# Two-block vision tower: who makes the tripled feature copies of the second attention, where weight rests are made, and how the last normed residual is formed

## The edit

Four things are changed.

- In the second attention VectorE makes the first of the three tripled copies (thrice_hi), ahead of its key copies; ScalarE makes the other two and loads its Exp table after them and not before.
- In the first attention the rests of the second and third part of the attention weights are no longer made before the attention's VectorE work: the second part's is made after the first rotary product, the third part's after the queries. TensorE waits for two parts before the values, and for the third before the output projection.
- GpSimd adds the second attention's bias to h after the values are done and no longer ahead of the rest keys.
- The last residual is one ScalarE pass in place, h = h * (1 + rstd) + shift; tile y and GpSimd's addition are gone. shift and 1 + rstd are made by VectorE after feature_lo(3) and no longer before it.

```diff
--- before.py
+++ after.py
@@ -224,7 +224,6 @@
         (start_rows,) = placed(r_work, ("start_rows", [P, TILES, EMBED], F32))
         (a0_raw,) = placed(r_att_raw, ("a0_raw", [P, ATT0_N], F32))
         (a1_raw,) = placed(r_att_raw, ("a1_raw", [P, ATT1_N], F32))
-        (y,) = placed(r_att_raw, ("y", [P, TILES, EMBED], F32))
         (a0,) = placed(r_att_w, ("a0", [P, 2, ATT0_N], F32R))
         (a1,) = placed(r_att_w, ("a1", [P, 2, ATT1_N], F32R))
         f0, f0_raw, f1, f1_raw = [], [], [], []
@@ -540,7 +539,6 @@
             pair_up_rests(0)
             pair_down_rests(0)
             power(2)
-            bias_rows(2, cut(cl, LATE_AT, "bproj1"))
             keys_rest()
             pool.wait_ge(down0_done, CHUNKS0 * 4)
             pair_up_rounded(1)
@@ -549,15 +547,13 @@
             pair_up_rests(1)
             pair_down_rests(1)
             pool.wait_ge(A[1]["v_done"], IMAGES // 2)
+            bias_rows(2, cut(cl, LATE_AT, "bproj1"))
             pair_up_rounded(2)
             pair_down_rounded(2)
             pair_up_rests(2)
             pair_down_rests(2)
             power(3)
 
-            pool.wait_ge(y_ready, TILES)
-            pool.wait_ge(gt_lo, 2)
-            pool.tensor_tensor(h[:], h[:], y[:], ALU.add).then_inc(h_biased, 1)
             for p in range(RING, PAIRS + 1):
                 if p < PAIRS:
                     pool.wait_ge(lin_done, UNITS * (p - RING + 1))
@@ -666,7 +662,7 @@
                     queries_keys(u, 0)
                     queries_keys(u, 1).then_inc(s["qk_done"], 1)
                 if layer == 0:
-                    pe.wait_ge(att_lo_ready, 3)
+                    pe.wait_ge(att_lo_ready, 2)
                     make_values(0)
                 for hf in range(2):
                     for u in range(first_q, units):
@@ -760,6 +756,8 @@
                 stay_busy(BUSY_BEFORE_OUTPUTS, 6)
                 turn_outputs(2)
                 turn_outputs(3)
+                if layer == 0:
+                    pe.wait_ge(att_lo_ready, 3)
                 rows_product(w, (2 * chunk, 2 * chunk + EMBED), s["ot_lo"], s["proj_done"])
 
             def gates(stage, name, experts):
@@ -977,10 +975,13 @@
 
             def attention(layer):
                 s = A[layer]
-                load_table(ACT.Exp)
+                if layer == 0:
+                    load_table(ACT.Exp)
                 act.wait_ge(x_lo_ready, 4 * (2 * layer + 1))
-                for k in range(3):
+                for k in range(layer, 3):
                     copy(*three_times(k)).then_inc(s["x_thrice"], 1)
+                if layer:
+                    load_table(ACT.Exp)
                 for hf in range(2):
                     images, cols = slice(hf * HALF_IMAGES, (hf + 1) * HALF_IMAGES), slice(hf * HALF, (hf + 1) * HALF)
                     act.wait_ge(s["k_ready"], 1)
@@ -1068,9 +1069,9 @@
                 act.activation(n[:, t, :], n[:, t, :], ACT.Copy, scale=factor[:, t:t + 1]).then_inc(n_scaled, 1)
             feature_hi(3)
             keep_rows(1, EXPERTS1)
-            act.wait_ge(shift_ready, 1)
+            act.wait_ge(shift_ready, 2)
             for t in range(TILES):
-                act.activation(y[:, t, :], h[:, t, :], ACT.Identity, bias=shift[:, t:t + 1], scale=rstd[:, t:t + 1]).then_inc(y_ready, 1)
+                act.activation(h[:, t, :], h[:, t, :], ACT.Identity, bias=shift[:, t:t + 1], scale=spread2[:, t:t + 1]).then_inc(y_ready, 1)
             act.wait_ge(lin_b1_ready, 1)
             act.wait_ge(lin_done, 1)
 
@@ -1227,11 +1228,6 @@
                 scaled(4)
                 row(3)
                 row(4)
-                if stage == 3:
-
-                    dve.wait_ge(rstd_ready, len(PARTS) * (stage + 1))
-                    dve.scalar_tensor_tensor(out=shift[:], in0=mean, scalar=-1.0, in1=rstd[:], op0=mult, op1=mult).then_inc(shift_ready, 1)
-
             def feature_lo(stage):
                 for k, (bank, lo, hi) in enumerate(TURNED):
                     dve.wait_ge(x_hi_ready, 4 * stage + k + 1)
@@ -1285,6 +1281,8 @@
                                 out=halves(dst[:]), in0=ps[:, 3 + 2 * k:5 + 2 * k, 0:HALF],
                                 scalar=ce[:, EARLY_AT["bqk"][0] + u:EARLY_AT["bqk"][0] + u + 1], in1=table,
                                 op0=add, op1=mult).then_inc(s["qk_read"], 1)
+                            if u == 0:
+                                att0_rests(1)
                         dve.wait_ge(s["qk_read"], 2 * p + 2)
 
                     dve.wait_ge(blank_ready, 9)
@@ -1311,7 +1309,10 @@
                         for b, g, e in ((hf * 8, 2, 3), (hf * 8 + 6, 1, 2)):
                             tt(diagonal(qz_a, b, g, e), place(turn1[:], b, g, e), place(turn2[:], b, g, e), add
                                ).then_inc(s["q_ready"], 1)
+                    att0_rests(2)
                 else:
+                    dve.wait_ge(x_hi_ready, 4 * 3)
+                    dve.tensor_copy(*three_times(0)).then_inc(s["x_thrice"], 1)
                     dve.wait_ge(s["qk_done"], 1)
                     dve.tensor_copy(halves(k_a[:]), ps[:, 3:5, 0:HALF]).then_inc(s["k_ready"], 1)
                     dve.wait_ge(s["qk_done"], 2)
@@ -1418,8 +1419,6 @@
 
             norm(0, add_start)
             feature_lo(0)
-            att0_rests(1)
-            att0_rests(2)
             attention(0)
 
 
@@ -1514,6 +1513,9 @@
 
             norm(3, add_output(1))
             feature_lo(3)
+            dve.wait_ge(rstd_ready, len(PARTS) * 4)
+            dve.scalar_tensor_tensor(out=shift[:], in0=moments[:, :, 0], scalar=-1.0, in1=rstd[:], op0=mult, op1=mult).then_inc(shift_ready, 1)
+            dve.tensor_scalar(spread2[:], rstd[:], 1.0, None, add).then_inc(shift_ready, 1)
             b1 = cut(cl, LATE_AT, "pair_b1")
 
             dve.tensor_scalar(lin_b1[:], b1, 1.0, None, add).then_inc(lin_b1_ready, 1)
@@ -1605,7 +1607,7 @@
             for hf, cols in enumerate(parts):
                 dve.wait_ge(last_hi, hf + 1)
                 tt(hid1_lo[:, slot, cols], hid1[:, 1, cols], hid1_hi[:, slot, cols].bitcast(F32), sub).then_inc(last_lo, 1)
-            dve.wait_ge(h_biased, 3)
+            dve.wait_ge(y_ready, TILES)
             for k in range(3):
                 if k < 2:
                     dve.wait_ge(sums_done, 2 + k + 1)
```

## What the kernel has to compute

```python
h = _L0_tok_ref(x, W_proj, b_proj)
h = jnp.concatenate([broadcast(cls_tok), h], axis=1)
h = h + _L0_attn_ref(_layernorm(h), ...)     # 12 heads of 16, rotary q and k
h = h + _L0_ffn_ref(_layernorm(h), ...)      # 4 experts of 768, the best one per token
h = h + _L1_attn_ref(_layernorm(h), ...)     # local window of 13, no rotary
h = h + _L1_ffn_ref(_layernorm(h), ...)      # 16 experts of 192, top 4
# _L1_ffn_ref returns its own input plus the expert sum:
#   t = x * rsqrt(mean(x*x) + EPS) * scale;  ...;  return x + out
```

## Baseline

| what | value |
|---|---|
| time, median of 3 runs | 327.93 us (327.54 to 329.45) |
| profiled execution, its own time | 329.41 us |
| profiled execution, span | 327.6 us |
| TensorE matmul busy | 311.4 us (95%) |
| VectorE busy | 224.0 us (68%) |
| ScalarE busy | 157.4 us (48%) |
| GpSimd busy | 121.0 us (37%) |
| granted TensorE clock, slice 155.6 to 163.8 us | 7 tenths; 9 or more in all others |
| chain that ended last, by engine | TensorE 76%, VectorE 11%, ScalarE 7%, issue 2% |

### One profiled run, no edit

One profiled execution on the slowest core, in us unless ns is written; L12 is line 12 of the kernel. 1 busy time (PEld: TensorE's weight loads), 2 busy tenths in 40 slices (PEclk: granted clock), 3 DMA queues, 4 the chain that ended last, 5 costly groups with the idle time before them and its releaser, 6 DMA issues.

```text
span 327.6 us, 6342 instructions
## 1 busy us (share of the span) xinstructions
PE 311.4 (95%) x2537; PEld 292.3 (89%) x2537; DVE 224.0 (68%) x479; ACT 157.4 (48%) x289; POOL 121.0 (37%) x135
## 2 busy tenths in 40 slices
PE   8989999989999999999799998869999999999995
PEld 7989988869999999997787797859999999999994
DVE  3778956687955875757545678575657777677665
ACT  5529922333222222206922223684685566757571
POOL 5061493735002925005651504034153837532000
PEclk9999999999999999999799999998999999999999
DMA  7999245011026060003217000031256171520001
GB/s 240 419 365 344 91 165 173 3 59 39 2 80 260 11 255 0 2 8 127 71 61 263 5 2 0 0 121 75 71 196 211 55 266 50 217 72 2 0 3 56
DMA packets 9101, 36.38 MB, mean 111 GB/s; under 512 B 928, under 2 KB 1648, under 8 KB 8432
## 3 DMA queue, kind: packets, MB, share of 16 engines
q1 hardware_dynamic: 5536, 21.03, 18.2%
q0 software_dynamic: 3536, 14.95, 12.8%
HBM read 35.52 MB, written 0.45 MB: 110 GB/s over the span
## 4 chain that ended last, share of the span: by engine, by line
PE 76%; DVE 11%; ACT 7%; issue 2%; DMA 1%; POOL 1%; SPq 0%; DVEq 0%; ACTq 0%
PE ps L577 73%; PE ps L710 2%; DMA w_raw<-in_w_embed 1%; DVE hid_lo L1160 1%; ACT gate_bc L966 1%; PE ps L741 1%; DVE hid L1160 1%; DVE prod L1555 1%; DVE stats L1172 1%; DVE n L1202 1%; ACT hid_hi L966 1%; DVE lin L1560 1%; DVE x_rest L1160 1%; POOL rstd L436 1%; DVE h L1160 1%
## 5 line engine op out<-in xcount | busy, mean ns | idle before, releaser
L459 POOL TENSOR_TENSOR f<-f_raw,f 128x386 fp32r<-128x386 f32 (+2 forms) x76 | 77.0, 1043 | 68.0 <-DMA f<-in_ffn 56.3
L577 PE MATMUL ps<-x_hi,f 128*128 128x296 f32 x288 | 65.0, 307 | 3.4 <-ACT act L1105 2.3
L577 PE MATMUL ps<-x_rest,f 128*128 128x296 f32 x288 | 63.0, 300 | 0.0
L1160 DVE TENSOR_TENSOR hid_lo<-hid,hid_hi 128x592 fp32r<-128x592 f32 (+1 forms) x49 | 41.6, 853 | 29.3 <-ACT hid_hi L966 28.5
L577 PE MATMUL ps<-f,hid_hi 128*128 128x192 f32 (+1 forms) x480 | 60.4, 268 | 0.5 <-DVE hid_lo L1160 0.3
L577 PEld LDWEIGHTS ps<-f,hid_hi 128*128 128x128 f32 (+1 forms) x480 | 56.6, 183 | 1.0 <-DVE hid_lo L1160 0.6
L577 PEld LDWEIGHTS ps<-x_hi,f 128*128 128x128 f32 x288 | 46.4, 192 | 4.6 <-issue 3.3
L577 PEld LDWEIGHTS ps<-x_rest,f 128*128 128x128 f32 x288 | 47.2, 190 | 0.0
L577 PE MATMUL ps<-x_lo,f 128*128 128x296 f32 x144 | 43.4, 301 | 0.0
L1060 ACT ACTIVATE hid<-ps,cl 128x592 f32<-128x592 f32 x24 | 18.2, 757 | 49.6 <-PE ps L577 48.7
L966 ACT ACTIVATE gate_bc<-ps 128x296 f32<-128x296 f32 x64 | 24.7, 412 | 23.6 <-PE ps L577 23.4
(11 more groups left out here) (167 smaller groups left out, 534.4 us busy)
## 6 DMA issues: line engine op xcount, KB each, us to landing
f_raw<-in_ffn SPq DMA_DIRECT2D x8, 769.0 KB, 4.2
f<-in_ffn POOLq DMA_DIRECT2D x8, 769.0 KB, 6.1
f_raw<-in_ffn SPq DMA_DIRECT2D x4, 1344.0 KB, 5.9
f<-in_ffn POOLq DMA_DIRECT2D x4, 1344.0 KB, 7.4
f_raw<-in_ffn SPq DMA_DIRECT2D x8, 288.0 KB, 5.6
f<-in_ffn POOLq DMA_DIRECT2D x8, 288.0 KB, 5.9
px_raw<-in_x SPq DMA_DIRECT2D x6, 296.0 KB, 5.4
a_raw<-in_att SPq DMA_DIRECT2D x1, 1152.0 KB, 8.5
```

What stands on the lines that cost most here:

```text
L459: last = pool.tensor_tensor(lo[:, at:to], raw[:, at:to], hi[:, at:to].bitcast(F32), ALU.subtract)
L577: return pe.matmul(o, lhs, rhs, start=start, stop=stop, skip_group_check=True)
L1160: return dve.tensor_tensor(o, a, b, op)
```

## Expected

TensorE, busy 95% of the span, was taken as the bound, so only ending its waits counts: 1.1 + 0.4 + 0.9 + 0.2 = 2.6 us, giving 325.3 us, range 323.6 to 326.9.

## Measured

Run time went down by 1.0%.

| | before | after |
|---|---|---|
| time, median | 327.93 us (7 runs, 327.45 to 329.49) | 325.21 us (7 runs, 323.41 to 325.78) |
| profiled execution, its own time and span | 329.41 us, 327.6 us | 324.96 us, 323.2 us |
| mean granted TensorE clock of the profiled execution | 0.988 | 0.993 |

The ratio is 0.9899, with a 95% interval of 0.9869 to 0.9929: 1% less. 325.3 us was forecast. The two profiled executions are 4.4 us apart and the medians 2.7; the experiments show what lies between.

The account below looks back on a forecast made before the run.

Parts of the forecast that it names:

- The second attention, forecast 1.1 us at the clock of 2.4 GHz: Second attention: with VectorE sharing the tripled copies, the values start near 157.2 us instead of 158.31, a gain of 1.1 us.
- at 600 ns for 592 elements VectorE's copy takes 1.8 us, so the third unit of keys and queries stalls for 1.0 us: Second attention: VectorE's thrice_hi delays its key copy to near 155.5 us, so the unit needing those banks stalls 1.0 us.
- 600 ns: Second attention: time taken for VectorE to copy 592 elements, from which thrice_hi was put at 1.8 us.
- The clock, counted with 0.4 us: Second attention, after the wait: the low granted clock costs about 1.7 us; the usual run may lack it, so 0.4 counted.
- The last norm, forecast 0.9 us: Last norm: VectorE's 0.84 us wait for rstd and 0.17 on shift, moved behind the feature rests, give 0.9 us.
- The first attention, forecast 0.2 us: First attention: the 0.43 us wait for the first rotary product goes, but the tripled copies bind soon after: 0.2 us.
- The GpSimd moves and the missing addition are off the path: GpSimd's moved work and its dropped addition in the last residual: off the path, with no term in the sum.
- The slower case: VectorE's strided copy takes twice as long and third-part rests delay the first attention's softmax: 329.0 us; slower given chance 0.02.

## Afterwards

### Why the prediction was right in its sum, and where its steps were not

The kernel went from 327.93 to 325.21 us, 2.7 us less, where 2.6 were forecast. The main cause is the second attention's three feature copies, of which VectorE now makes one: with this part alone the kernel took 326.07 us against 328.83, and 1.5 us less when executions of the same mean clock are compared. Of these 1.5 us the scores of the second attention, which begin earlier, give 1.1, and the last layer gives 0.3. Beside that TensorE no longer sits idle for 2.1 us, a wait that in about half of the executions of the old kernel went with a stretch at 1.2 GHz behind it. The last norm gives another 1.0 us. Compared at the same mean clock, the whole change is worth 2.5 us.

- **The second attention, forecast 1.1 us at the clock of 2.4 GHz.** The number held for this stage because two errors cancelled, which was luck. The step "at 600 ns for 592 elements VectorE's copy takes 1.8 us, so the third unit of keys and queries stalls for 1.0 us" failed: the copy took 1.08 us, and the unit started 0.05 us after its bank was read. The values came 2.0 us earlier, not 1.1. The step left out was what ScalarE does next: its table load (1.28 us) had moved between its copies and the key tables, and the scores waited 0.89 us for the eighth table. Without the clock's dip the old kernel's scores would have come 6.72 + 4.07 = 10.8 us after the attention's first matmul (an estimate: the values began after 6.72 us, and eight images of them took 4.07 us at 2.4 GHz in the kernel with the table load put back); in the changed kernel they came after 9.71, hence 1.1. With the table load put back ahead of the copies the values came 0.46 us later and the scores 0.50 us earlier. So moving the table load bought nothing that these runs can show; sharing the copies did. The forecast also had no term for the 0.3 us of the last layer: with the copies shared, ScalarE copies the gates out 0.77 us after TensorE begins to turn them and not 1.04, in four profiles of each kind. What makes it quicker there stays open.
- **Why 600 ns misled.** The group's mean mixed two kinds of copy. The instructions of that line, before:

```profile
L1461 DVE CAST hid_hi<-hid x24: 453/470/1262, 75.8 to 142.1; 128x592 fp32r<-128x592 f32 x24
```

  The view gives shortest, median and longest: 470 ns is the rule, and the ones near 1.2 us stand beside a running GpSimd instruction (not each copy beside one is long: two took 0.47 and 0.49 us). In the kernel in which only the copies were changed, GpSimd's bias addition ran beside the first 0.44 us of VectorE's tripled copy, and that took 1.38 us, not 1.08. The Trainium skill, page "VectorE: DVE Perf Modes", section "Mode 2×_2P — use both read ports for one tensor", says that a one-source copy within SBUF can produce two elements per cycle in float32 too. The trace agrees: 592 elements read from SBUF took 0.47 us and the same number read from PSUM 0.78, and the tripled copy's 1184 elements more cost only 0.61 us, where three times the 600 ns had been counted. The Trainium skill, page "Advanced Engine Details and Errata", section "VectorE Performance Modes", says that the second port is shared with GpSimd and that the two block each other. The 1.38 us and the 1.2 us copies fit that, and the two short ones beside GpSimd show that it does not always cost time.
- **The clock, counted with 0.4 us.** The reasoning (the median may not have this dip) was right in kind: the dip comes in some executions and not in others. At 0.990 or less the old kernel took a median of 329.18 us and at 0.993 to 0.995 327.61, so one stretch of low clock is worth 1.6 us. With the copies changed it was almost gone (1 of 26 executions of the three kernels that have them; 19 of 42 of the kernel before). That the idle wait brings it, and not something else that the change moved, is shown by filling the wait with unused matmuls: 0 of 12, against 6 of 16 of the old kernel in the same session. How much of it a median contains depends on how often it happened in that session. Its average share is 0.7 us (19 of 42 times 1.6). But four of the seven executions behind the 327.93 us took 327.45 to 327.93 and the other three 328.95 to 329.49, so by its time that median stands with the executions that had no dip, and it holds little or nothing of the 1.6. The 2.7 us that were measured are therefore close to the 2.5 at the same clock, and that the counted 0.4 us fitted the sum is luck: the last layer's 0.3 stood in its place. The two profiled executions lie 4.4 us apart since the old one had this dip and the new one did not.
- **The last norm, forecast 0.9 us.** VectorE's wait for rstd and the shift behind it stood ahead of the feature rests. Moved behind them, the step from ScalarE's rounded features to VectorE's rests went from 1.57 to 0.54 us. With this alone, executions of the same clock were 0.8 and 1.0 us shorter. The medians over all executions hid it (328.27 against 328.83) because ten of those twelve executions had the low clock.
- **The first attention, forecast 0.2 us.** It gave 0.1 (from the last feature rest to the scores 12.21 us before and 12.13 after).
- **"The GpSimd moves and the missing addition are off the path".** Held: these parts together with the order of the weight rests, alone, gave 328.94 against 328.83 us, with an interval of the ratio from 0.9995 to 1.0045.
- **The slower case** (a copy of twice the length) did not come. It rested on the 1.8 us, which were already too long, and on later scores in the first attention, which came no later.

Still open: why ScalarE copies the gates out 0.3 us sooner once the copies are shared; why the wait for the copies brings the low clock in some executions only; whether the 0.5 us that the scores wait for the table load can be had in the time (the profile says so, the medians of 324.96 and 325.21 us from different sessions can't tell), and why one execution of the changed kernel had a mean clock of 0.989, since it has no profile.

### What to carry to other kernels

When work moves from one engine to another, follow both engines to their next deadline: a copy that ends sooner is worth only what the engine's next product (here the key tables, behind a table load that was put in between) allows. Take the duration of one instruction from shortest and median, not from a group's mean, and look at what GpSimd does beside the long ones. And when times fall into two groups, compare executions at the same granted clock, since a small change can be hidden by how often the low clock came. And when the parts found in one stage add up to less than the runs show, look at the later stages too: here 0.3 us lay in a stage that the shared copies did not touch.

### What the runs showed of the hardware

- After an idle wait of 2.1 us in an otherwise busy stretch, TensorE ran some 3 us at 1.2 GHz, beginning 0.8 to 0.9 us after its matmuls had resumed, in all three profiles that show a mean clock of 0.988 or 0.989. Such a mean clock (0.990 or less) came in 36 of 66 executions of the three kernels that have the wait, and in 1 of 38 without it or with it filled. A wait of 2.0 us in the last layer goes with such a stretch in all eight profiles (the windows 216 to 220 us of the changed kernel's trace are at 0.57); there the clock fell as early as 0.4 us before the matmuls resumed and as late as 1.1 us after. The Trainium skill, page "TensorE: Matmul & The Clock Gate", section "What's actually happening", says that 1.2 GHz is the default and that activity releases the throttle. These traces fit that, and add that one wait of about 2 us can be enough to bring the low clock back.
- A copy within SBUF on VectorE, 128 x 1776 with a repeated (stride 0) input dimension, float32 to fp32r: 1.08 us alone, 1.38 us with GpSimd beside it for 0.44 us. ScalarE needs 1.68 to 1.71 us for the same.
